# Loading TensorE's column registers for six expert tiles at a time

### What does this kernel compute?

```python
router_logits = jnp.einsum('sbh,eh->sbe', hidden_states, router_w)
routing_indices = jnp.argmax(router_logits, axis=-1)
for e in range(E):                                   # E = 8, I = 352
    mask = (routing_indices == e)[..., None]
    xe = jnp.where(mask, hidden_states, 0.0)
    g = jnp.einsum('sbh,ih->sbi', xe, gate_w[e])
    u = jnp.einsum('sbh,ih->sbi', xe, up_w[e])
    ye = jnp.einsum('sbi,hi->sbh', jax.nn.silu(g) * u, down_w[e])
    out = out + jnp.where(mask, ye, 0.0)
...
x = _layernorm(x + _L0_ffn_ref(x, ...), axis=-1)
```

### What does the change do?

VectorE writes the table already multiplied by 128. TensorE loads one register for each tile, but for up to six tiles in one group, two steps ahead of the first tile that uses them. Part 0 has groups of 6, 6 and 5 tiles (at the start of steps -2, 4 and 10), part 1 nine groups of 6 (at steps 15, 21, and so on). The first group waits for the table and stands behind step -3, which follows the last output sums.

```diff
-        NR, NX, NV, NG, NH, NO = 32, 4, 24, 6, 3, 12
+        NR, NX, NV, NG, NH, NO, NE = 32, 4, 24, 6, 3, 12, 6
...
-                ins = v.tensor_copy(expert_at[0][:, 0:TA], expert_ps)
+                ins = v.tensor_scalar(expert_at[0][:, 0:TA], expert_ps, float(P), None, ALU.mult)
...
-                    ins = v.tensor_copy(expert_at[1][:, :], expert_f[:, :])
+                    ins = v.tensor_scalar(expert_at[1][:, :], expert_f[:, :], float(P), None, ALU.mult)
...
+        column_of = {}
+
+        def columns(first, last):
+
+            part, at = slot(first)
+            _, loaded = nc.values_load_multi_w_load_instructions(
+                expert_at[part][0:1, at:at + last - first], engines=[mybir.EngineType.PE], min_val=0, max_val=(E - 1) * P)
+            column_of.update(zip(range(first, last), loaded))
+
         def expert_pe(eng, step):
 
             mm, tr = nc.tensor.matmul, nc.tensor.transpose
+            ahead = step + 2
+            part, at = slot(ahead)
+            if 0 <= ahead < NF and at % NE == 0:
+                if ahead == 0:
+                    eng.wait_ge(s_table_a, n_table_a)
+                columns(ahead, min(ahead + NE, TA if part == 0 else NF))
             tile = step + 3
...
             if 0 <= tile:
-                part, n = slot(tile)
-                at = eng.value_load(expert_at[part][0:1, n:n + 1], min_val=0, max_val=E - 1) * P
+                at = column_of[tile]
```

### What did one profiled run look like?

One profiled execution on the slowest core, in us unless ns is written; L12 is line 12 of the kernel. 1 busy time (PEld: TensorE's weight loads), 2 busy tenths in 40 slices (PEclk: granted clock), 3 DMA queues, 4 the chain that ended last, 5 costly groups with the idle time before them and its releaser, 6 DMA issues.

```text
span 804.6 us, 13616 instructions
## 1 busy us (share of the span) xinstructions
PE 678.4 (84%) x3513; PEld 504.9 (63%) x3513; DVE 605.8 (75%) x1535; ACT 420.1 (52%) x1286; POOL 660.5 (82%) x814
## 2 busy tenths in 40 slices
PE   4566979999998989999898898687778969999990
PEld 1224546575565755657556575566566969999990
DVE  2049999999999999999999999999973543343430
ACT  3553535756457564665646656424322445666661
POOL 0578989999999999999999999999855765766664
PEclk9897889999999999999999999879968999999995
DMA  3632323334333244333443324302735556767730
GB/s 106 187 90 52 106 74 83 96 100 112 97 82 99 80 116 117 82 98 85 118 110 84 98 66 112 108 1 81 260 125 135 212 189 199 247 235 238 232 111 11
DMA packets 135917, 97.27 MB, mean 121 GB/s; under 512 B 95630, under 2 KB 110225, under 8 KB 135714
## 3 DMA queue, kind: packets, MB, share of 16 engines
q1 hardware_dynamic: 130514, 87.66, 36.8%
q0 software_dynamic: 4320, 8.43, 3.3%
q10 hardware_dynamic: 1008, 0.31, 0.2%
HBM read 39.80 MB, written 31.43 MB: 89 GB/s over the span
## 4 chain that ended last, share of the span: by engine, by line
DVE 42%; PE 33%; POOL 12%; issue 5%; ACT 3%; DMA 2%; SPq 1%; DVEq 0%; POOLq 0%; ACTq 0%
PE banks L427 10%; DVE banks L1555 8%; DVE upd L1545 7%; PE banks L863 7%; DVE banks L1531 6%; DVE prod L1515 5%; PE banks L440 5%; DVE banks L1541 4%; DVE mix L1535 4%; DVE upd L1526 3%; POOL q_prod L1113 3%; PE banks L648 2%; POOL u L1113 2%; PE banks L635 1%; POOL solve L1113 1%
## 5 line engine op out<-in xcount | busy, mean ns | idle before, releaser
L1113 POOL TENSOR_TENSOR q_prod<-s_keep,q_gam 128x512 f32<-128x512 f32 x128 | 139.9, 1097 | 14.3 <-ACT s_keep L897 14.1
L897 ACT ACTIVATE s_keep<-banks 128x128 f32<-128x128 f32 x128 | 49.8, 389 | 166.0 <-DVE upd L1545 166.0
L648 PE MATMUL banks<-q_prod,ident 128*128 128x256 f32 x496 | 117.0, 391 | 22.4 <-POOL q_prod L1113 22.4
L648 PEld LDWEIGHTS banks<-q_prod,ident 128*128 128x128 f32 x496 | 94.2, 195 | 46.6 <-POOL q_prod L1113 34.1
L427 PE MATMUL banks<-xs_t,w_tile 128*128 128x128 f32 x852 | 109.1, 279 | 3.5 <-ACT silu L468 3.5
L537 DVE TENSOR_TENSOR hid<-banks,silu 128x384 f32<-128x384 f32 x71 | 39.6, 558 | 96.1 <-PE banks L427 85.6
L1555 DVE TENSOR_REDUCE banks<-upd 128x128 f32<-128x640 f32 x127 | 105.1, 828 | 7.2
L863 PE MATMUL banks<-kkqk,ident 128*128 128x320 f32 x256 | 90.7, 519 | 19.6 <-POOL kkqk L1113 13.7
L427 PEld LDWEIGHTS banks<-xs_t,w_tile 128*128 128x128 f32 x852 | 102.6, 195 | 4.5 <-issue 4.4
L1531 DVE TENSOR_REDUCE banks<-prod 128x64 f32<-128x576 f32 x128 | 93.7, 732 | 0.0
L635 PE MATMUL banks<-x_ct,w_proj 128*128 128x512 f32 x160 | 81.4, 643 | 14.2 <-DVE no_token L1753 11.3
(11 more groups left out here) (175 smaller groups left out, 1463.6 us busy)
## 6 DMA issues: line engine op xcount, KB each, us to landing
w_tile<-gate_up_we SPq DMA_DIRECT2D x71, 352.0 KB, 2.7
xs<-x_sorted SPq DMA_DIRECT2D x71, 64.5 KB, 2.3
x_ct<-in_x_ct SPq DMA_DIRECT2D x16, 256.0 KB, 3.1
out<-beta SPq DMA_DIRECT2D x16, 256.0 KB, 2.6
out<-v_s SPq DMA_DIRECT2D x16, 256.0 KB, 2.6
b_h<-out SPq DMA_DIRECT2D x16, 256.0 KB, 3.2
v_h<-out SPq DMA_DIRECT2D x16, 256.0 KB, 3.4
q_dram<-kq_s SPq DMA_DIRECT2D x16, 256.0 KB, 4.0
```

Source lines behind the costliest of these rows:

```text
L648: i = mm(out, ident[:, :], q_prod[m][:, :, d, :], start=(m == 0 and d == 0), stop=(d == DH - 1), skip_group_check=True)
L1113: b.step(label, win, lambda: tt(out, x, y, op))
```

### How long did it take before?

| what | us |
|---|---|
| median of three executions (lowest, highest) | 807.13 (806.18, 807.56) |
| the profiled execution's own time | 806.43 |
| its span | 804.6 |
| TensorE matmul busy | 678.4 (84%) |
| TensorE matmul busy, 680 to 780 us of the span (5 stretches of 20) | 20.00 in each, granted clock 1.00 |
| TensorE idle from 659 on until the first rows of part 1 came (L419 <- DMA) | 5.3 |
| TensorE idle before the first down matmul, 620.9 ("issue") | 0.3 |
| GpSimd in the chain of waits | from 779.82 (L513) to the last scatter (L504) at 794.28 |
| the bounds assert behind each loaded register, ns | 18 |

### Faster or slower?

New time over old: 1.0198, so slower.

The changed kernel took 824.01 us (median of 10 executions, 816.53 to 827.58), the kernel before 806.61 us (10 executions on the same chip, 803.48 to 809.35). The ratio of the two is put at 1.0198, with a 95% interval of 1.0161 to 1.0234: slower, by 16 us by that ratio and by 17.4 us from median to median. The profiled execution of the changed kernel took 821.56 us, its span is 819.8 us, against 806.43 and 804.6 us before.

A forecast was written before the change was run, and what follows sets the result against it. The prediction took TensorE's array, not its queue, as the limit where the change acts. Its sum was 807.13 - 0.3 (idle time gone) + 0.5 (group at step 4), about 807.3 us, with a range of 806.0 to 809.0.

The forecast's parts named there:

- The array is the limit and the single loads are hidden: Steady stretch of the expert tiles: TensorE's array has no gaps, so cutting 71 waits for a load to 12 gives back 0.
- The queue is some 1.9 us ahead: Steady stretch: TensorE's queue runs some 1.9 us ahead of the array, read from the load of about 742.3 us.
- The burst is about 1.4 us: At each group the queue stands still about 1.4 us: one load of 0.37 us and six times 0.17 us.
- No gap from the nine groups of part 1: Part 1, steady stretch: the queue, 1.9 us ahead, covers each group's burst, so no gap was expected.
- The way to a slower kernel that the prediction named: Part 1: lead smaller than the burst, nine gaps of about 0.4 us, 3.6 us in all, ending at 810.9 us.
- The group at step 4: Behind the router's matmuls, where the queue is less far ahead, before the last count: a cost of 0.3 to 1 us.
- The group at step 10: Falls before the 5.3 us in which TensorE waits for rows of part 1 anyway; no cost was added.
- The first group lies under a wait for ScalarE: First group of part 0: its burst is hidden under a wait for ScalarE; no cost was added.
- The idle 0.3 us before the first down matmul goes: Before the first down matmul: 0.3 us of idle time goes, a gain set against the cost at step 4.
- the tail is GpSimd's: End of the kernel: GpSimd's scatters set the time, so earlier last down matmuls give nothing.

### Why was the prediction wrong?

The cause, outright: loading and checking the registers of six tiles in one go holds TensorE's instruction queue for 2.5 to 3.8 us, while the array has 17 matmuls, 1.88 us of work, in front of it. The array ran dry eight times in the steady part of the expert tiles, for 11.3 us in all, and once ahead of the last count of tokens (at step 4), which with the half clock around it cost 4.6 us in the changed kernel's trace. Timed beside the kernel before, which took 806.1 us there, the changed kernel with groups of one tile took 805.3 us; with groups of four, 1.5 to 1.9 us long, 807.1 us; with groups of six whose bounds checks were left out, 809.9 us.

Step by step:

- *The array is the limit and the single loads are hidden, so fewer loads give back nothing.* Right. With 71 single loads the array is busy in all 20.00 of every 20 us of the steady stretch, both in the kernel before and in the changed one with groups of one tile, whose ratio came out at 0.9993 (0.9971 to 1.0015). Nothing was left to give back.
- *The queue is some 1.9 us ahead.* Right: 17 matmuls, 1.88 us, at every group that opened a gap in the steady stretch. The Trainium skill says in "Perfetto Trace Analysis", Sequencer Loop, that a sequencer pushes an engine instruction into a queue and executes a control instruction itself. The trace agrees: during the load nothing new is handed out, and the array works off just what was queued. In "TensorE: Matmul & The Clock Gate", under the architectural detail of the array, the Trainium skill gives TensorE's queue depth as 64; no run here counts entries, and the trace decides for this kernel: 17 fp32 matmuls with their weight loads.
- *The burst is about 1.4 us: one load of 0.37 us and six times 0.17 us.* This is the step that failed, in both of its terms. The load of six took 0.84 to 2.06 us in the steady stretch. I had taken it from the load of one value on TensorE and a load of four on SyncE, 0.30 us; four values on TensorE took 0.33 to 0.74 us. And a value's register work took 0.28 us from start to start; I had added the lengths of its two records, 0.151 and 0.018 us, and left out the time between them, which was in the trace before: a register operation at 744.78, its assert at 744.99 and the next instruction of the queue at 745.07. With that alone the burst would have come out at 0.37 + 6 x 0.28 = 2.1 us, over 1.88: by estimate eight gaps of 0.2 us, under 2 us in all. The load, 0.5 to 1.7 us longer than the 0.37 us put for it, made the rest of the 11.3 us. The Trainium skill, in "Perfetto Trace Analysis", Summary, says that of an instruction of the sequencer alone the profile reports the execution, and that waiting and the passing on of semaphores are hidden. That fits records that are shorter than their spacing; which part the 0.11 us between them are, no run here shows.
- *No gap from the nine groups of part 1.* Wrong, by the step above: eight gaps, 11.3 us. The way to a slower kernel that the prediction named, the queue's lead being smaller than the burst, is what happened, but it was priced at 0.4 us a gap and 3.6 us in all, where the gaps were 0.7 to 2.0 us.
- *The group at step 4, behind the router's matmuls, costs 0.3 to 1 us.* Right in place, wrong in size and in the reason: 4.6 us up to the last count. The queue was no less far ahead there than elsewhere (17 matmuls, 1.80 us), but the stop lasted 3.8 us. The array stood for 2 us, and 6.8 us passed at a granted clock of 0.50, which the sum had no term for and where the kernel before had 1.00 throughout. With the groups left in part 0 alone this stage was 3.0 us longer than before and the kernel took 810.0 us against 806.1, so this loss does reach the end by itself.
- *The group at step 10 falls before a wait anyway.* The trace agrees: it opened a gap of 1.2 us of idle time, and the wait for part 1's rows behind it shrank from 5.3 to 3.5 us.
- *The first group lies under a wait for ScalarE.* It does: its stop of 3.8 us ended before that wait did, which took 2.2 us with it and without it.
- *The idle 0.3 us before the first down matmul goes, and the tail is GpSimd's.* Both hold. The first down matmuls follow the matmul before without a gap, and from the last down matmul to the end it was 20.31 us in both traces.

The change traded 71 short stops that the queued matmuls hid for 12 long ones, ten of which opened a gap. It lowered the sum of the queue's work (the loads of the table took 31.9 us in all before and 17.9 us after), and the sum was never the limit; the length of each stop was.

Shown by experiments: that the grouping alone costs the time, that without the register work behind the loads the gaps of part 1 fall from 11.3 to 0.8 us, that the load's address adds 0.8 to 1.2 us to every second load, and that step 4's delay is not taken up later. Not shown: why the clock fell around step 4. With groups of six without their bounds checks the gap there was only 0.3 us, and the clock still fell to 0.50 from 634.6 to 638.0, while gaps of 2 us in part 1 left it at 1.00. Nor is it shown that the change lengthened the half clock at the start of part 1, which cost 1.2 us: with groups of one tile and no gap it lasted 6.8 us as well (and cost 0.6), and with groups of four 3.4 us, as before the change.

### What carries over to other kernels?

In these traces work of TensorE's instruction queue was free only while each single stop was shorter than what the array still had queued. In another kernel, measure that lead at the place itself, as the matmuls that start behind the stop's start, and compare it with the longest stop, not with the sum. Price a run of queue instructions by the distance between their starts, never by the lengths of their records. If registers are to be loaded in groups, keep a group under the lead (four values, 1.5 to 1.9 us, just fitted 1.88 us here), start it at an aligned address, and keep it away from points that other engines' work hangs on.

### What did the runs show of the hardware that was not expected?

- A load of six values by TensorE takes 2.0 to 2.15 us when its address is 8 bytes behind a multiple of 16, and 0.8 to 1.3 us (once 1.5, and once 2.0 in the group of step -2) when it starts at such a multiple; moving the groups to multiples of 32 bytes took the four long loads of part 1 away.
- The time of a load does not follow the count of its values: medians of 0.30 us for one, 0.46 for groups of mostly four, and 0.88 for the nine aligned groups of six. Four values cost half as much again as one, six nearly twice as much as four.
- A gap of 0.3 us was followed by 3.4 us at half the clock in one place (step 4 of the kernel without checks), and gaps of 2 us in another (part 1 of the changed kernel) by none.
